# A new static order of all steps, tensor_reduce for small VectorE operations, and warm-up products in any free bank

### What does this kernel compute?

```python
# layer 0 (value = key = ctx, query = x)
v, k, q = (t.reshape(B, -1, 16, 16) @ w for t, w in ((ctx, wv), (ctx, wk), (x, wq)))
scores = where(mask == 0, -1e20, einsum('bqhd,bkhd->bhqk', q, k))
attn = softmax(scores / sqrt(256))
x = layernorm(einsum('bhqk,bkhd->bqhd', attn, v).reshape(B, S, E) @ w_out + b_out + x, g1, beta1)
x = layernorm(relu(x @ w_ff1 + b_ff1) @ w_ff2 + b_ff2 + x, g2, beta2)
# layer 1
h = layernorm(x, ln1_g, ln1_b);  x = x + mha(h, h, h, ..., mask)
h = layernorm(x, ln2_g, ln2_b);  x = x + mha(h, ctx, ctx, ...)
h = layernorm(x, ln3_g, ln3_b)
return x + relu(h @ ff_w1 + ff_b1) @ ff_w2 + ff_b2
```

### What was edited?

The scheduler gets a new table of durations, now with a time of its own for what an engine occupies and for the lag until others see its result. It also models VectorE and GpSimd holding each other up in some operations (`SHARED`), and transfers that pass one wire in the order in which they are issued. Ranks and load times are new numbers, so the order of all steps on all engines and the bank of every product change. In two steps VectorE's small tensor_scalar and scalar_tensor_tensor become tensor_reduce; in the second layer's self-attention the high part stays tensor_scalar, since it adds a column. The constant of the layer norm is kept in a third column beside the variance, set once by a memset, so that a sum replaces the addition. Warm-up products went into the bank of the product that follows, once that bank was released; now they go into whichever bank the scheduler expects to be free first, and before the wait for the product's own bank. Their number is 0.8 of the expected gap, without the running balance of before.

```diff
-WARM_US, WARM_SHARE, WARM_MOST, WARM_FIRST, WARM_NEXT = 0.22, 0.6, 40, 7, 3
+WARM_US, WARM_SHARE, WARM_MARGIN, WARM_FIRST, WARM_NEXT = 0.22, 0.8, 0.1, 7, 3
...
+SHARED = {"nz": 0.2, "ct": 0.0, "lz": 0.0, "ln": 0.0, "ln1": 0.0}
...
+        clear, spot = min((max(free[e], t), (k, n)) for k in ("one", "pair") for n, t in enumerate(units[k]))
...
+        if e == "vector":
+            if kind in SHARED:
+                begins = at + SHARED[kind]
+                if pool_end > begins:
+                    us = us + (pool_end - begins)
+                shared = (begins, at + us)
+            else:
+                shared = (shared[0], -1.0)
+        if e == "gpsimd" and kind != "load":
+            if shared[0] - 0.1 <= at < shared[1] - 0.02:
+                free["vector"] = max(free["vector"], at + us)
+            pool_end = at + us
...
         if kb:
             wire = max(wire, end) + kb / KB_PER_US
-            done[x] = wire + LATENCY_US
+            done[x] = wire + lands
...
-    count, lack, now = {}, 0.0, taken[0][0]
-    for start, end, x in taken:
-        lack = max(0.0, lack + WARM_SHARE * (start - now))
-        fits = not (x[0] == "pv" and x[3] % 2 or x[0] in ("o", "ff2") and x[3])
-        count[x] = min(WARM_MOST, int(lack / WARM_US)) if fits else 0
-        lack = max(0.0, lack - count[x] * WARM_US + (WARM_SHARE - 1.0) * (end - start))
-        now = end
-    return count
+    count, spots, last = {}, {}, {}
+    for start, end, x, clear, spot in taken:
+        count[x] = int(WARM_SHARE * max(0.0, start - clear - WARM_MARGIN) / WARM_US) if clear < start else 0
+        spots[x] = (*spot, last.get(spot))
...
-            ins = nc.vector.tensor_scalar(high.bitcast(F32R), found, -1.0, None, ALU.mult)
+            found, high = (m_tok[:, s, hs, :, n, :, 0] for n in range(2))
+            ins = nc.vector.tensor_reduce(high.bitcast(F32R), found.unsqueeze(4), AX.X, ALU.max, negate=True)
...
-                        last = nc.vector.scalar_tensor_tensor(low, found, -1.0, high, ALU.mult, ALU.subtract)
+                        both = m_tok[:, s, hs, :, :, :, 0].rearrange("p t n h k -> p t h k n")
+                        last = nc.vector.tensor_reduce(m_tok[:, s, hs, :, 1, :, 1], both, AX.X, ALU.add, negate=True)
...
-                        nc.vector.tensor_scalar(vare[:, s], mv[:, s, :, 1], EPS, None, ALU.add).then_inc(eps_added.sem, 1)
+                        nc.vector.tensor_reduce(vare[:, s], mv[:, s, :, 1:3], AX.X, ALU.add).then_inc(eps_added.sem, 1)
...
+                    if WARMERS[step]:
+                        name, n, before = WARM_SPOTS[step]
+                        left = evacuated[n] if name == "one" else scores_taken[n]
+                        if before and not past("pe", left.sem, left.after(before)):
+                            pe.wait_ge(left.sem, left.after(before))
+                        warm(one_ps[:, n] if name == "one" else pair_ps[:, n, 0], WARMERS[step])
                     if is_score(step):
...
-                        warm(pair[:, 0], WARMERS[step])
...
-                        warm(d, WARMERS[step])
```

More of the change, by code:

```diff
@@ L74 @@
 SIDES = (0, 2, 3, 4)
-WARM_US, WARM_SHARE, WARM_MOST, WARM_FIRST, WARM_NEXT = 0.22, 0.6, 40, 7, 3
-COST = {
[3 rows of a table removed]
[L84 to L87, removed]
[3 rows of a table removed]
[L91 to L97, removed]
-}
@@ L99 @@
[L99 to L102, removed]
+WARM_US, WARM_SHARE, WARM_MARGIN, WARM_FIRST, WARM_NEXT = 0.22, 0.8, 0.1, 7, 3
+OCCUPIES = {
+    "tensor": {"qp": (0.86, 0.16), "mx": (0.24, 0.26), "ex": (0.24, 0.26), "mx1": (0.68, 0.16), "ex1": (0.68, 0.16),
+               "nm": (0.22, 0.17), "turn": (0.15, 0.1), "fold": (0.86, 0.17), "m1": (0.32, 0.1), "swap": (0.22, 0.17),
[11 rows of a table added]
+    "sync": {"dma": (0.6, 0.0)},
+}
@@ new lines @@
+BEHIND = {("tensor", "scalar"): 0.04, ("tensor", "vector"): 0.06, ("vector", "tensor"): 0.055, ("vector", "gpsimd"): 0.08,
+          ("gpsimd", "vector"): 0.035, ("scalar", "vector"): 0.035, ("scalar", "tensor"): 0.12, ("gpsimd", "tensor"): 0.055,
+          ("scalar", "gpsimd"): 0.08, ("vector", "scalar"): 0.095, ("gpsimd", "scalar"): 0.06, ("sync", "tensor"): 0.05,
+          ("sync", "scalar"): 0.05, ("sync", "vector"): 0.05}
+GIVEN = {"tensor": 0.0, "vector": 0.055, "scalar": 0.12, "gpsimd": 0.05, "sync": 0.05}
@@ L103 @@
+SHARED = {"nz": 0.2, "ct": 0.0, "lz": 0.0, "ln": 0.0, "ln1": 0.0}
+ENGINES = ["tensor", "vector", "scalar", "gpsimd", "sync"]
+STACK_LANDS, ROWS_LANDS, NM_LANDS, STORE_LANDS, LOAD_LANDS = 1.4, 2.7, 1.25, 0.9, 1.4
+STACK_KB, ROWS_KB, NM_KB, STORE_KB = 105, 32, 16, 256
+KB_PER_US, WIRE_FREE_AT = 230.0, 8.0
 LOAD_KB = {"ctx0": 256, "ctx1": 256, "x0": 256, "x1": 256, "w_out": 256, "mask1": 64, "sides": 8,
            "kraw1": 768, "xT1": 256, "ctxT0": 256, "ctxT1": 256,
[1 row of a table removed]
[1 row of a table added]
            "ff2_0": 1024, "ff2_1": 1024, "qkv1": 768, "qkv2": 768, "wo": 512}
-WIRE_FREE_AT = 7.0
@@ L108 @@
-FREE_AT = {"tensor": 5.4, "vector": 7.0, "scalar": 4.6, "gpsimd": 4.8, "sync": 4.6}
-LANDS = {**{("tensor", ("qp", 0, 0, c)): 5.4 for c in range(PAIRS)},
-         **{("scalar", ("kt", 0, 0, c)): 8.2 if c else 6.8 for c in range(PAIRS)}}
+FREE_AT = {"tensor": 6.65, "vector": 8.72, "scalar": 6.4, "gpsimd": 4.45, "sync": 5.95}
+LANDS = {**{("tensor", ("qp", 0, 0, c)): 6.7 for c in range(PAIRS)},
+         **{("scalar", ("kt", 0, 0, c)): 9.9 for c in range(PAIRS)},
+         ("gpsimd", ("load", "kraw1", 0)): 9.7}
@@ L127, in __init__, with add @@
         self.ops = {}
-    def add(self, engine, step, kind, needs=(), takes=None, gives=(), kb=0, own=0.0):
-        kind = kind if (engine, kind) in COST else "dma"
+    def add(self, engine, step, kind, needs=(), takes=None, gives=(), kb=0, own=0.0, lands=0.0):
+        kind = kind if kind in OCCUPIES[engine] else "dma"
+        us, lag = OCCUPIES[engine][kind]
         takes = [takes] if takes and isinstance(takes[0], str) else list(takes or ())
-        self.ops[engine, step] = (COST[engine, kind] + own, list(needs), takes, list(gives), kb)
+        self.ops[engine, step] = (us + own, list(needs), takes, list(gives), kb, lag, lands, kind)
 def plan():
@@ L153, in plan @@
         first = ([(G, EARLIER[n])] if n in EARLIER else []) + ([x for s in range(LANES) for x in ((G, ("rx", 0, s)), (V, ("lz", 0, s)), (G, ("be", 0, 0)))] if n == "rows3" else [])
-        p.add(G, ("load", n, 0), "load", first, kb=kb, own=2 * COST[G, "load"] if n == "kraw1" else 0.0)
+        p.add(G, ("load", n, 0), "load", first, kb=kb, own=1.0 if n == "kraw1" else 0.0, lands=LOAD_LANDS)
     dense(("fold", 0, 0), "fold", [(G, ("load", "w_out", 0))], [A])
@@ L191, in plan @@
                 p.add(DMA_OF[step], step, "dma", [((V if part else A), ("q", l, s))] + scores_done,
-                      gives=[("qT", ("q", l, s))] if part else (), kb=STACK_KB)
+                      gives=[("qT", ("q", l, s))] if part else (), kb=STACK_KB, lands=STACK_LANDS)
             if l:
@@ L198, in plan @@
                 p.add(V, ("k", l, s), "k", [(A, ("k", l, s))], gives=[("one", ("k", l, s))])
-                dense(("v", l, s), "v", ([(V, ("hl", l, s))] if l == 1 else low_ctx) + weights + [(T, ("pv", l - 1, s, GROUPS - 1))], [])
+                dense(("v", l, s), "v", ([(V, ("hl", l, s))] if l == 1 else low_ctx) + weights + [(T, ("pv", l - 1, s, g)) for g in range(GROUPS)], [])
                 p.add(V, ("v", l, s), "v", [(T, ("v", l, s)), (G, ("load", f"rows{l}", 0))], gives=[("one", ("v", l, s))])
@@ L204, in plan @@
                 p.add(DMA_OF[step], step, "dma", [((V if part else A), made)] + scores_done,
-                      gives=[("kT", made)] if l == 1 and r == 2 else (), kb=STACK_KB)
+                      gives=[("kT", made)] if l == 1 and r == 2 else (), kb=STACK_KB, lands=STACK_LANDS)
             p.add(Y, ("rows", l, s), "dma", scores_done, kb=ROWS_KB,
-                  own=COST[Y, "dma"] if l == 1 else 0.0)
+                  own=OCCUPIES[Y]["dma"][0] if l == 1 else 0.0, lands=ROWS_LANDS)
             stacked = [(DMA_OF[kind, l, s, r], (kind, l, s, r)) for kind in ("stq", "stk") for r in range(3 if l else 0)]
             ready = stacked + [(Y, ("rows", l, s))] + ([(A, ("m1", 2, 0))] if l == 1 else [])
-            biased = COST[T, "bias"] if l == 1 else 0.0
+            biased = "1" if l == 1 else ""
             for hs in range(2):
@@ L218, in plan @@
                             ready = [(V, ("qp", 0, s, c)), (ADD_ON[s, c], ("ka", 0, s, c))]
-                        p.add(T, step, "mx", ready, takes=("pair", step), own=biased)
+                        p.add(T, step, "mx" + biased, ready, takes=("pair", step))
                         p.add(V, step, "mx", [(T, step)], gives=[("pair", step)])
@@ L224, in plan @@
                 p.add(A, step, "nm", [(T, step)], gives=[("one", step)])
-                p.add(Y, step, "dma", [(A, step)], kb=NM_KB)
```

(170 more changed lines are left out.)

2 lines of the change are left out of this document (1 added, 1 removed), and 19 rows, old and new, of tables (COST, LOAD_KB, OCCUPIES).

### Where does the old version spend its time?

One profiled execution on the slowest core, in us unless ns is written; L12 is line 12 of the kernel. 1 busy time (PEld: TensorE's weight loads), 2 busy tenths in 40 slices (PEclk: granted clock), 3 DMA queues, 4 the chain that ended last, 5 costly groups with the idle time before them and its releaser, 6 DMA issues.

```text
span 218.0 us, 3915 instructions; the slowest of 8 cores (213.4 to 218.0 us)
## 1 busy us (share of the span) xinstructions
PE 192.9 (88%) x1564; PEld 133.7 (61%) x1564; DVE 152.2 (70%) x291; ACT 101.1 (46%) x162; POOL 68.8 (32%) x91
## 2 busy tenths in 40 slices
PE   7664589889979999979999999998878999999994
PEld 3232234455469999947756667577434555889982
DVE  4769889976885156589979676779999868650101
ACT  2494237499954437211362635813117778151210
POOL 6399437107867485932000003003000004030000
PEclk9999599999999999999999999999999999999999
DMA  6783027032725423272630000324410000000011
GB/s 136 175 292 120 14 51 229 23 119 72 232 96 141 174 60 135 72 289 75 268 147 3 9 4 6 145 65 177 152 51 3 6 5 3 2 0 3 0 48 48
DMA packets 7538, 19.87 MB, mean 91 GB/s; under 512 B 1188, under 2 KB 1580, under 8 KB 7168
## 3 DMA queue, kind: packets, MB, share of 16 engines
q0 software_dynamic: 2592, 11.08, 15.9%
q1 hardware_dynamic: 4536, 8.00, 10.5%
q10 hardware_dynamic: 392, 0.55, 1.2%
HBM read 12.41 MB, written 0.52 MB: 59 GB/s over the span
## 4 chain that ended last, share of the span: by engine, by line
PE 56%; DVE 30%; ACT 5%; issue 3%; POOL 3%; DMA 2%; ACTq 0%; DVEq 0%; POOLq 0%
DVE m_tok L1082 13%; PE one_ps L1193 13%; PE one_ps L1347 12%; PE one_ps L1405 7%; PE pair_ps L1387 7%; PE one_ps L1329 5%; PE pair_ps L1382 5%; ACT probs L977 3%; DVE nm_tok L1104 2%; DMA hid<-in_mask 2%; PE one_ps L1284 2%; PE one_ps L1316 1%; DVE q_stack L1016 1%; DVE hT L1064 1%; PE pair_ps L1199 1%
## 5 line engine op out<-in xcount | busy, mean ns | idle before, releaser
L1082 DVE TENSOR_REDUCE m_tok<-pair_ps 128x4 f32<-128x1024 f32 x48 | 56.6, 1216 | 7.2 <-PE pair_ps L1387 7.1
L977 ACT ACTIVATE probs<-pair_ps 128x1024 f32<-128x1024 f32 x48 | 47.1, 1021 | 26.8 <-PE pair_ps L1387 26.4
L873 POOL TENSOR_TENSOR res<-y,row 128x256 f32<-128x256 f32 x12 | 8.5, 731 | 85.3 <-DVE y L1140 81.9
L1140 DVE TENSOR_TENSOR y<-one_ps,res 128x512 f32<-128x512 f32 x10 | 6.9, 692 | 33.3 <-issue 13.8
L1347 PE MATMUL one_ps<-ff_w,hid 128*128 128x256 f32 x128 | 29.3, 379 | 0.0
L1193 PE MATMUL one_ps<-hT,ff_w 128*128 128x256 f32 x192 | 26.5, 291 | 1.8 <-DVE pv_t L1114 1.2
L1193 PEld LDWEIGHTS one_ps<-hT,ff_w 128*128 128x128 f32 x192 | 24.2, 188 | 3.4 <-DVE hT L1064 1.6
L1387 PE MATMUL pair_ps<-k_stack,q_stack 64*128 64x256 f32 x192 | 23.4, 335 | 3.0 <-POOL k_stack L788 1.8
L1405 PE MATMUL one_ps<-probs,v_ones 128*32 128x256 f32 x384 | 25.3, 384 | 0.7 <-ACT probs L977 0.7
L961 ACT ACTIVATE hid<-one_ps,col 128x256 f32<-128x256 f32 x32 | 13.4, 471 | 26.9 <-PE one_ps L1193 25.4
L1347 PEld LDWEIGHTS one_ps<-ff_w,hid 128*128 128x128 f32 x128 | 23.7, 190 | 2.9
(11 more groups left out here) (115 smaller groups left out, 283.0 us busy)
## 6 DMA issues: line engine op xcount, KB each, us to landing
q_stack<-qT SPq DMA_DIRECT2D x12, 256.0 KB, 2.5
ff_w<-in_ff POOLq DMA_DIRECT2D x4, 512.0 KB, 5.5
ff_w<-in_ff POOLq DMA_DIRECT2D x2, 1024.0 KB, 5.1
ff_w<-in_qkv POOLq DMA_DIRECT2D x2, 768.0 KB, 5.5
k_stack<-kT SPq DMA_DIRECT2D x6, 256.0 KB, 2.6
k_stack<-ctxT SPq DMA_DIRECT2D x6, 256.0 KB, 2.7
row<-in_rows POOLq DMA_DIRECT2D x2, 512.0 KB, 5.9
probs<-in_ctxT POOLq DMA_DIRECT2D x3, 256.0 KB, 3.6
```

The source lines that it names most:

```text
L977: nc.scalar.activation(probs[:, UNIT["probs", key], kt].rearrange("p n s -> p (n s)"), pair_ps[:, UNIT["pair", step]].rearrange("p h k s - ...
L1082: nc.vector.tensor_reduce(found, pair_ps[:, UNIT["pair", step]], AX.X, ALU.max).then_inc(taken(step).sem, 1)
```

### What were the times without the change?

| what | value |
|---|---|
| time, median of 3 runs | 221.45 us (220.9 to 223.47) |
| profiled execution, span of its slowest core (its own time isn't listed apart) | 218.0 us |
| spans of the eight cores | 213.4 to 218.0 us |
| TensorE busy | 192.9 us (88%) |
| VectorE busy | 152.2 us (70%) |
| ScalarE busy | 101.1 us (46%) |
| GpSimd busy | 68.8 us (32%) |
| chain that ended last | PE 56%, DVE 30%, ACT 5%, issue 3%, POOL 3%, DMA 2% |
| warm-up products | 71 products, 21.3 us of TensorE |

### Faster or slower?

New time over old: 0.9622, so faster.

The changed kernel took 212.32 us (median of 4 runs, 211.67 to 213.91) against 221.62 us for the kernel before: a ratio of 0.9622, with a 95% interval of 0.9554 to 0.9691. The prediction was 212 us. Medians are over all runs of a kernel, but ratios only use the runs near its fastest without a die at a lower clock, so the two can differ: on one of the two chips of the experiments the kernel before has a median of 221.68 us over all its runs and of 218.4 us over those.

The account below looks back on a forecast made before the run. In the first attention block, where the change acts most surely, VectorE and not TensorE was taken to set the end. Removing 4.1 + 1.5 + 2.5 + 1.5 = 9.6 us takes 221.45 to about 212 us, range 203 to 221 us.

Parts of the forecast that it names:

- The held operation: First attention block: a 16-element VectorE operation of 4.24 us, held up by GpSimd, is freed as tensor_reduce; 4.1 us leave the chain.
- The clock: After the idle stretch at 20 to 30 us: granted clock no longer falls to 0.66, products run faster; 1.5 us.
- The warm-up products: Nine pieces on the chain, 4.8 us in all, move into free banks ahead of the wait; 2.5 us counted.
- The order: At 90 to 100 and 150 to 170 us: new order fills part of the hollows where TensorE waits; 1.5 us.
- The other side that was named: Late transfer or GpSimd operation idles TensorE, clock drops, about 10 us lost: 224 us or more; slower by over 1%: 0.11.

### Why was the prediction right, and where it was not?

**Main cause.** The gain of 9.3 us comes from two of the three parts. Writing VectorE's small operations as tensor_reduce, in the old order and with the old warm-up products, took the kernel from 220.81 to 215.91 us. With the new place of the warm-up products as well, still in the old order, it took 211.58 us, on a chip on which the kernel before took 221.68 us. The whole change, with its new order, takes 212.32 us: the order adds nothing that these runs can show. The two parts lean on each other in the new order: with the old small operations, the new place of the warm-up products brought nothing (218.12 us without it, 219.53 us with it in the shortest of four runs), since a small operation was then held for about 5 us on every core.

**The held operation: right, its size in part by luck.** The prediction said that one 16-element operation of 4.24 us was held up by GpSimd's element-wise work, and that tensor_reduce would free 4.1 us, and 1.5 us more from the clock that fell to 0.66 after it. Alone, tensor_reduce gave 4.9 us of these 5.6. That GpSimd holds such operations is shown: beside a GpSimd addition the first of the two operations took 0.15 us as tensor_reduce and 0.68 us in the old form, and with the old form put back into the changed kernel the second took 5.03 us, and it ended 0.04 us after GpSimd's last operation in a row. In the kernel before it waited for three GpSimd operations in a row, from 20.29 to 23.99 us, although by the profile it had started 0.50 us ahead of the first. The Trainium skill, page "SBUF — State Buffer", section "SBUF: two separate sides", says that VectorE and GpSimd share one pair of SBUF ports under an exclusive lock, which a VectorE operation with two SBUF inputs takes. The trace agrees that the small operation is blocked as a whole (4.24 us against a median of 0.176 us).

The 4.9 us are not all that operation's, though. In the profile before it was held on four of the eight cores. From its start to the next negated maximum these took 12.8 to 13.3 us, the others 7.8 to 8.0 us: 5.2 us between the means, the 4.1 us of the operation and about 1.1 us behind it. By the end of the first feed-forward 3.1 us of the difference were left, and the spans differ by 2.7 us. Other small operations were held on every core, the first of the two taking 0.65 to 0.70 and 1.23 to 1.36 us where tensor_reduce takes 0.15 to 0.16 us, and the prediction did not count what they cost. So the cores without the long stall gained as well: their spans were 213.4 to 214.9 us, against 209.7 to 214.0 us on all cores with tensor_reduce alone.

**The clock: given back, then lost elsewhere.** With tensor_reduce alone the mean granted clock was 0.992 to 1.000 on every core, and the fall at 20 to 30 us was gone, as predicted. In the whole change it is 0.949 to 0.990: the slowest core had 0.66 from 30 to 40 us and 0.76 from 150 to 160 us. The old order with both other parts keeps 0.991 to 1.000, so the lower clock comes with the new order.

**The warm-up products: right mechanism, the term too small.** The prediction counted 2.5 us for taking them off the chain. Measured were 4.3 us in the old order (215.91 to 211.58 us, on two chips) and 4.6 us in the new one (216.92 to 212.32 us). By the ratios to the kernel before it is 0.9%, about 2 us, in the old order and 2.3%, about 5 us, in the new one, so only the second is clearly more than forecast. In the old order 4.9 us of warm-up pieces left the chain, 6.2 down to 1.28 us. That products in wrongly foreseen gaps cost something, for which the prediction took off 2.3 of 4.8 us, isn't seen in these times. The products themselves are needed: without the later ones the kernel takes 218.86 us, at a clock of 0.921 to 0.952.

**The order: the step that failed.** The prediction counted 1.5 us for filling hollows, stretches in which TensorE waits for VectorE, from 90 to 100 and from 150 to 170 us. With the other two parts in place the new order gave nothing by medians: 212.32 us with it, 211.58 us without it. With tensor_reduce and the old warm-up products it gave nothing either: 216.92 us with it, 215.91 us without it, on one chip. The ratios 0.9622 and 0.9699, with intervals that overlap, leave room for a small gain. The profiles show where it is lost. As a mean over the eight cores, the stretch from the end of the first feed-forward to the addition at about 140 us takes 57.7 us in the changed kernel and 55.7 us in the old order with both other parts; the last stretch, to the final addition, takes 66.4 and 67.1 us. So the new order costs 2.0 us in the stretch that holds the first of the predicted places and gives back 0.7 us behind it. TensorE was busy for 8.40 and 10.00 us of the two slices from 90 to 110 us before, and for 8.80 and 8.40 us after. From 150 to 170 us it is busier than before (9.74 and 9.72 us against 8.10 and 8.26 us), in part because the clock is at 0.76 there. The chain after the first feed-forward runs for 5.8 us through transfers, from 87.54 to 93.38 us, where the chain before held none; whether these cost the 2.0 us was not tried. Alone, with the old operations, the order gave 2.7 us: in it the small operation ran for 0.17 us in the first negated maximum, which tensor_reduce reaches without a new order.

**The total.** 212 us was forecast as 4.1 + 1.5 + 2.5 + 1.5 = 9.6 us of gain; 9.3 us were measured, by medians as 4.9 + 4.3 + about 0. That the total is so close is luck: the first two terms together were 0.7 us too large, the warm-up term was too small by 1.8 us, and the order term was too large by 1.5 us. The other side that was named, a late transfer or GpSimd operation in the new order that lets TensorE idle and drop to the low clock, did come in part: the clock is lower, and a transfer stands on the chain. It cost less than the warm-up products brought in.

### What carries over to other kernels?

Look for a small VectorE operation whose longest execution is many times its median, and look at GpSimd in just that stretch; changing the form of the operation can be worth more than a new order (here 4.9 us against 2.7 us, each alone). Look at it on every core: the slowest core sets the time, and four of eight cores had the long stall. Put warm-up work ahead of the wait and into a free bank: here about as many products gave 4.6 us more there than behind the release, once the small operations were no longer held. When several things change at once, do each alone and the rest without it, since the order gave 2.7 us by itself and nothing that could be measured beside the other two.

### What did the runs show of the hardware that was not expected?

- Whether the operation is held hangs on very little. On core 3 of the kernel before it started 0.07 us after a GpSimd addition ended and took 4.24 us; on core 0 it started 0.08 us after one ended and took 0.18 us, with a GpSimd transfer being issued in both cases.
- The held operation waits through a row of GpSimd operations, not for one: three of 1.26 to 1.27 us before, and six, until 25.10 us, with the old form in the changed kernel.
- Where warm-up products stand on TensorE can decide whether VectorE is held: in the new order with the old form, no core was held in the first negated maximum with the old warm-up products, and every core for 4.96 to 5.10 us with the new ones.
- The one small operation that stayed tensor_scalar, in the second layer's self-attention, took up to 1.31 us in the changed kernel, against a median of 0.23 us; in the old order its longest was 0.23 us. In the new order it ran beside four GpSimd additions, from 99.70 to 104.65 us.
- A few products decide the clock: without the 44 warm-up products behind the first ten, the slowest core's granted clock was 0.59 from 160 to 170 us, where TensorE was busy for 8.95 us at that lower clock; the slowest core of the changed kernel had 1.00 there.
